# DLRM interaction tower: a new order of each turn on all engines, with grams in pieces of 32 samples and the dense layers two turns behind

## The chip, the cores and the metric

The kernel runs on one core of one Trainium2 chip. Its time is the device time of one execution in microseconds (us). Before the change it is 397.67 us, the median of three runs (397.42 to 406.31).

## What is computed

A batch of 2048 samples has 128 dense features and 26 ids. Each id picks a row of 128 numbers from its own embedding table, so a sample has 27 vectors of length 128. All 351 inner products between different vectors of one sample go, with the dense features, into three dense layers:

```python
e = stack([tbl_0[ids[:, 0]], ..., tbl_25[ids[:, 25]]], axis=1)          # 2048 x 26 x 128
combined = concatenate([dense[:, None, :], e], axis=1)                  # 2048 x 27 x 128
interactions = einsum('bfd,bgd->bfg', combined, combined)
z = concatenate([dense, interactions[:, iu, ju]], axis=1)               # 128 + 351
h = concatenate([z, dense], axis=1)                                     # 607
h = maximum(h @ W_top1 + b_top1, 0)                                     # 512
h = maximum(h @ W_top2 + b_top2, 0)                                     # 256
y = h @ W_top3                                                          # 1
```

## The kernel before

The batch is worked in eight turns `i` of 256 samples. A turn has two halves `h = 2i` and `2i + 1` of 128 samples. Engines run programs of their own, in program order, and meet only through semaphores, so the order in which each `turn(i)` is written is the order of the work.

- **Selects.** The ten smallest tables (1000 rows each) lie in SBUF as a high and a low part (`tab_hi`, `tab_lo`). VectorE (DVE) builds for table `k` eight onehots `[125 x 256]` from the ids (`make_onehot(i, k)`, a ring of 16, so two tables ahead), TensorE (PE) multiplies them with the table (`select(i, k)`, 16 matmuls), and ScalarE (ACT) copies the result into `xt` (`copy_selected`). In turn 0 ACT and DVE also split the tables as they arrive (`split_hi`, `split_lo`).
- **Gathers.** The other 16 tables are gathered row by row by GpSimd (POOL), 16 indirect DMAs per half into `rows_sb`. PE transposes them in five groups per half (`turn_rows(h, g)`: four groups of four rows of features, the last of one; the dense features are the first row), ACT copies each group into `xt` (`copy_turned`). `turn_ps` has two banks, so a group waits for the copy of the group two before.
- **Grams.** `grams(h, b)` takes 64 samples of a half: 64 small matmuls 27 x 27 from `xt` into bank `b` of `gram_ps` (the profile counts two matmul records for each). It waits until all ten selects of the turn and all five groups of the half are copied. DVE copies the bank to `gram_sb` (`copy_gram`), SyncE (SP) writes it to DRAM when the turn's four are there (`write_z`) and reads the 351 products back in the layout of layer 1 (`read_z`, 15 DMAs).
- **Layers.** `split_z` on DVE splits the products into high and low parts; `layer1(i, u)` is 12 matmuls for each of four blocks `u`, `layer2(i, m)` 12 matmuls for each of two, `result(i)` the last layer. ACT applies bias and ReLU, DVE makes the low part of the hidden values (`split_h1`). `split_x` does the same for the dense features.

Before the change, PE's turn `i` is: select 0, grams(2i-1, 0), layer2 of turn i-2, select 1, grams(2i-1, 1), layer2 of i-2, select 2, result(i-2), selects 3 to 9 with the groups of half 2i after selects 3, 5, 7 and 9, then grams(2i, 0), a group, grams(2i, 1), the four layer-1 units of turn i-1 with a group after two and after four of them, and the last two groups. In the last turn the last half is written and read as half turns (`write_half`, `read_half`), and its layer 1 runs chunk by chunk (`last_dense`, `last_chunk`, `last_layer2`).

SP's DMAs run in one queue in program order; a wait in it holds back all that is behind. `SCRATCH` is the buffer (bytes per SBUF partition) for the descriptors of POOL's DMAs.

## Time and profile before

| | us |
|---|---|
| median of three runs | 397.67 |
| the profiled execution | 401.69 |
| its span | 399.9 |
| PE busy | 333.5 |
| DVE busy | 267.8 |
| POOL busy | 254.9 |
| ACT busy | 177.8 |

The span is the stretch that the profile covers; all times of rows count from its start. Turn 0 begins with it, the first selects of turns 1 to 7 begin at about 57, 106, 150, 195, 239, 284 and 327 us, and the grams of the last half stand at 375. A row of the timeline gives a start, a length, the engine, the line and the operation; what stands in square brackets at its end is how long the engine had stood idle before it, and which engine's event ended that. "issue" there means that the profile shows nothing that was waited for. A matmul in a stream starts before the one ahead of it has ended, so lengths of single matmuls add up to more than the time they take.

### The profile page before, as it was taken

The numbers are of one execution on the slowest core, as the hardware profiler recorded it, in microseconds if no ns is written. First come the engines' busy times: TensorE is split into PE (matmuls) and PEld (weight loads), VectorE is DVE, ScalarE is ACT, GpSimd is POOL, SyncE is SP. The second block draws the span as 40 slices with busy tenths as digits, with TensorE's granted clock in tenths as the row PEclk, the third lists the DMA queues.
The fourth block names the chain that finished last, engine by engine and source line by source line (L and its number), as shares of the span: only waits on it lengthen the run. The fifth ranks groups of instructions, "written<-read, shape, count | busy, mean of one in ns | idle before, by whom it ended". The sixth has DMA issues, their size and how long they took to land.

```text
span 399.9 us, 14663 instructions
## 1 busy us (share of the span) xinstructions
PE 333.5 (83%) x6352; PEld 311.2 (78%) x6352; DVE 267.8 (67%) x783; ACT 177.8 (44%) x295; POOL 254.9 (64%) x264
## 2 busy tenths in 40 slices
PE   0867678978899889988899789988899889988666
PEld 0756568867889789987899688987899788987665
DVE  4999589945759576884759666874679565951311
ACT  2354472642625463362625462453535372545304
POOL 6777777777777777777766777577757777300000
PEclk9999999995999999998999999999999899999959
DMA  8998436435253523462253423462243424301020
GB/s 220 261 247 200 134 88 212 117 80 146 54 174 98 149 63 95 151 167 76 54 184 81 150 55 95 141 149 85 79 147 76 142 54 144 109 16 55 16 64 0
DMA packets 34057, 46.26 MB, mean 116 GB/s; under 512 B 20360, under 2 KB 23560, under 8 KB 33993
## 3 DMA queue, kind: packets, MB, share of 16 engines
q1 hardware_dynamic: 25034, 28.44, 24.3%
q0 software_dynamic: 8192, 16.79, 16.0%
q8 instruction: 50, 0.82, 0.8%
q10 hardware_dynamic: 767, 0.09, 0.1%
q14 instruction: 14, 0.11, 0.1%
HBM read 38.21 MB, written 7.09 MB: 113 GB/s over the span
## 4 chain that ended last, share of the span: by engine, by line
PE 70%; ACT 9%; DVE 9%; issue 4%; DMA 4%; SPq 3%; DVEq 0%
PE select_ps L630 33%; PE gram_ps L658 12%; PE mlp_ps L672 8%; PE mlp_ps L684 6%; DVE onehot L518 5%; ACT xt L392 5%; PE turn_ps L645 5%; PE mlp_ps L674 3%; DMA xt<-in_tbl 2%; SPq L256 2%; DVE tab_lo L493 2%; ACT xt L381 1%; DMA late<-z_dram 1%; ACT late L399 1%; PE select_ps L746 1%
## 5 line engine op out<-in xcount | busy, mean ns | idle before, releaser
L353 POOL DMA_INDIRECT rows_sb<-in_tbl,idx x256 | 254.0, 992 | 89.0 <-issue 74.4
L518 DVE TENSOR_SCALAR onehot<-ids_sb,row_ids_f 125x256 fp32r<-125x256 int32 x640 | 195.8, 379 | 28.3 <-PE select_ps L630 27.8
L630 PE MATMUL select_ps<-onehot,tab_hi 125*128 125x256 f32 x640 | 163.7, 294 | 21.3 <-DVE onehot L518 20.2
L630 PE MATMUL select_ps<-onehot,tab_lo 125*128 125x256 f32 x640 | 158.2, 285 | 0.1
L630 PEld LDWEIGHTS select_ps<-onehot,tab_hi 125*128 125x128 f32 x640 | 123.2, 193 | 26.5 <-issue 22.3
L630 PEld LDWEIGHTS select_ps<-onehot,tab_lo 125*128 125x128 f32 x640 | 123.6, 193 | 0.3 <-issue 0.3
L392 ACT COPY xt<-turn_ps 128x512 f32<-128x512 f32 (+1 forms) x80 | 82.5, 1094 | 21.9 <-PE turn_ps L645 21.9
L658 PE MATMUL gram_ps<-xt 128*27 128x27 f32 x4096 | 54.8, 196 | 24.6 <-ACT xt L392 11.7
L658 PEld LDWEIGHTS gram_ps<-xt 128*27 128x27 f32 x4096 | 45.5, 107 | 36.0 <-issue 18.4
L381 ACT COPY xt<-select_ps 128x256 f32<-128x256 f32 x50 | 34.1, 681 | 65.2 <-PE select_ps L630 64.0
L645 PE MATMUL turn_ps<-ident,rows_sb 128*128 128x128 f32 x272 | 42.3, 281 | 10.0 <-ACT xt L392 10.0
L530 DVE COPY gram_sb<-gram_ps 128x432 f32<-128x432 f32 x32 | 19.4, 605 | 41.2 <-PE gram_ps L658 41.2
L645 PEld LDWEIGHTS turn_ps<-ident,rows_sb 128*128 128x128 f32 x272 | 31.8, 143 | 12.3 <-issue 11.9
L565 DVE TENSOR_TENSOR h_lo<-late,h_hi 128x256 fp32r<-128x256 f32 x32 | 13.7, 430 | 28.7 <-ACT h_hi L402 22.9
L385 ACT COPY xt<-select_ps 128x128 f32<-128x128 f32 x30 | 12.7, 423 | 38.2 <-PE select_ps L630 36.7
L399 ACT ACTIVATE late<-mlp_ps,b_sb 128x256 f32<-128x256 f32 x28 | 13.3, 474 | 33.4 <-PE mlp_ps L674 33.4
L672 PE MATMUL mlp_ps<-z_hi,w1z_hi 117*128 117x256 f32 x84 | 26.0, 310 | 0.9 <-DVE z_lo L551 0.9
L672 PE MATMUL mlp_ps<-z_lo,w1z_hi 117*128 117x256 f32 x84 | 24.5, 292 | 0.9 <-issue 0.9
L672 PE MATMUL mlp_ps<-z_hi,w1z_lo 117*128 117x256 f32 x84 | 24.6, 292 | 0.0
L406 ACT ACTIVATE late<-mlp_ps,b_sb 128x256 f32<-128x256 f32 x14 | 6.6, 475 | 34.7 <-PE mlp_ps L684 34.7
L684 PE MATMUL mlp_ps<-h_hi,w_hi 128*128 128x256 f32 x56 | 17.2, 307 | 1.0 <-DVE h_lo L565 1.0
L672 PEld LDWEIGHTS mlp_ps<-z_hi,w1z_hi 117*128 117x128 f32 x84 | 17.0, 202 | 1.2 <-issue 1.0
(82 smaller groups left out, 284.3 us busy)
## 6 DMA issues: line engine op xcount, KB each, us to landing
ids_sb<-in_ids_cols SPq DMA_DIRECT2D x24, 384.0 KB
z_dram<-gram_sb SPq DMA_DIRECT2D x7, 864.0 KB
rows_sb<-in_tbl,idx POOLq DMA_INDIRECT x256
xt<-in_tbl SPq DMA_DIRECT2D x8, 448.0 KB
late<-z_dram SPq DMA_DIRECT2D x84, 26.0 KB
rows_sb<-in_dense SPq DMA_DIRECT2D x16, 64.0 KB
ids_sb<-in_ids_cols SPq DMA_DIRECT2D x8, 128.0 KB
late<-in_w SPq DMA_DIRECT2D x4, 256.0 KB
```

What stands on the lines that cost most here:

```text
L353: gp.indirect_dma_start(out=rows_sb[:, h % 2, f, :], out_offset=None, in_=gathered_tables[f - 1], in_offset=bass.IndirectOffsetOnAxis(ap=i ...
L381: act.copy(xt[:, s:s + 2, :, R + k:R + k + 1].rearrange("d a p f -> d a (p f)"), select_ps[:, bank, 0:COLS].rearrange("d (a p) -> d a p", a=2)
L392: act.copy(xt[:, h % SLOTS, :, g * GROUP:g * GROUP + n].rearrange("d p f -> d f p"), turn_ps[:, t % 2, 0:n * P].rearrange("d (f p) -> d f ...
L399: act.activation(h1[:, u % 2, :], mlp_ps[:, u % 2, 0:COLS], ACT.Relu, bias=b1_sb[:, u:u + 1]).then_inc(mlp_copied, 1)
L518: ins = dve.tensor_scalar(onehot[:, (c0 + c) % RING, :], ids_sb[0:VP, n % 2, k % IDS_PART, :], row_ids_f[:, int(k == NS - 1), r:r + 1], No ...
L530: dve.tensor_copy(dst, gram_ps[:, b, 0:HQ * F].rearrange("p (q g) -> p g q", g=F)).then_inc(gram_copied, 1)
L565: dve.tensor_tensor(h1_lo[:, u, :], h1[:, u % 2, :], h1_hi[:, u, :].bitcast(F32), ALU.subtract).then_inc(h1_lo_ready, 1)
L630: mm = pe.matmul(select_ps[:, s % 2, 0:COLS], tab[:, VAT[k] + r, :], onehot[:, (c0 + c) % RING, :], start=(r == 0 and tab is tab_hi), stop ...
L645: mm = pe.transpose(turn_ps[:, t % 2, m * P:(m + 1) * P], rows_sb[:, h % 2, g * GROUP + m, :], ident[:, :])
L658: mm = pe.matmul(gram_ps[j * QUAD:j * QUAD + F, b, q * F:(q + 1) * F], xt[:, s, p, :], xt[:, s, p, :], start=True, stop=True, tile_positio ...
L672: pe.matmul(o, w[:, c, u, :], z[:, c, :], start=(c == 0 and n == 0), stop=False)
L684: mm = pe.matmul(mlp_ps[:, u % 2, 0:COLS], w[:, c, m, :], h[:, c, :], start=(c == 0 and n == 0), stop=(c == C1 - 1 and n == 2))
```

## The change

All five engine programs get a new order. On PE a turn `i` now begins with grams(2i-2, 1), the last of the turn before, then selects 1 to 9 with, between them: groups 3 and 4 of half 2i-1 after selects 1 and 2; the grams of half 2i-1 in four pieces after selects 3 to 6; the groups of half 2i after selects 4 to 8; the layer-1 units of turn i-2 after selects 4 to 7. Then layer2(i-2, 0), a piece of grams(2i, 0), group 0 of half 2i+1, layer2(i-2, 1), the other piece, group 1, result(i-2), select 0 of the next turn and group 2. A piece is 32 samples, 32 of the 64 matmuls. Layer 1 thus runs two turns behind and not one, and the dense features' split parts get two buffers (`x_hi`, `x_lo`), for which `SCRATCH` is halved. In turn 0 DVE makes the onehots of tables 0 and 1 ahead of the first low parts; the splits of the weights move from the ends of turns 0 and 1 into turn 1, between its onehots. In the last turn layer 1 of turn 6 runs after grams(14, 1), and its layer 2 after the grams of half 15. The count of matmuls is the same.

```diff
-SCRATCH = 8192
+SCRATCH = 4096
+    PIECE = HQ // 2
-        x_hi = sb("x_hi", [P, COLS], F32R)
+        x_hi = sb("x_hi", [P, 2, COLS], F32R)
...
             for i in range(1, TURNS):
+                load_ids(i, 2)
                 load_dense(2 * i + 1)
...
-                load_ids(i, 2)
-                write_z(i - 1)
+                for n in range(3, NPART):
+                    load_ids(i, n)
                 if i < LAST:
                     load_dense(2 * i + 2)
...
-                read_z(i - 1)
-                for n in range(NPART - NPART // 6, NPART):
-                    load_ids(i, n)
+                write_z(i - 1)
                 if i < LAST:
                     load_ids(i + 1, 0)
                     load_ids(i + 1, 1)
+                read_z(i - 1)
+                if i >= 2:
+                    store_y(i - 2)
...
+            def first_turn():
+                make_onehot(0, 0)
+                make_onehot(0, 1)
+                for k in range(NS):
+                    split_lo(k)
+                    if k >= 2:
+                        make_onehot(0, k)
+
             def turn(i):
...
+                if i == 0:
+                    first_turn()
+                else:
+                    make_onehot(i, 2)
+                    copy_gram(2 * i - 2, 1)
+                    make_onehot(i, 3)
+                    if i >= 2:
+                        split_z(i - 2)
+                    for k in range(4, NS):
+                        if i == 1:
+                            weight(k - 4)
+                        make_onehot(i, k)
+                        if k == 5:
+                            copy_gram(2 * i - 1, 0)
+                        if i >= 2 and k in (6, 7, 8, 9):
+                            split_h1(i - 2, k - 6)
+                        if k == 7:
+                            copy_gram(2 * i - 1, 1)
+                    if i == 1:
+                        weight(6)
+                split_x(2 * i)
                 if i < LAST:
                     make_onehot(i + 1, 0)
+                    make_onehot(i + 1, 1)
+                copy_gram(2 * i, 0)
                 split_x(2 * i + 1)
...
+            copy_gram(2 * LAST, 1)
+            split_z(LAST - 1)
+            for u in range(C1):
+                split_h1(LAST - 1, u)
+            copy_gram(2 * LAST + 1, 0)
+            copy_gram(2 * LAST + 1, 1)
             for c in range(ZC):
                 split_half(0, c)
-            copy_gram(2 * LAST + 1, 0)
-            copy_gram(2 * LAST + 1, 1)
...
-            def grams(h, b):
-                pe.wait_ge(turned_copied, (h + 1) * GROUPS)
-                pe.wait_ge(selected_copied, (h // 2 + 1) * NS)
-                if h:
+            def grams(h, b, piece):
+                if b == 0 and piece == 0:
+                    pe.wait_ge(turned_copied, (h + 1) * GROUPS)
+                    pe.wait_ge(selected_copied, (h // 2 + 1) * NS)
+                if h and piece == 0:
                     pe.wait_ge(gram_copied, 2 * h + b - 1)
                 s = h % SLOTS
-                for q in range(HQ):
+                for q in range(piece * PIECE, (piece + 1) * PIECE):
...
             def turn(i):
-                for k in range(NS):
+                if i:
+                    grams(2 * i - 2, 1, 0)
+                    grams(2 * i - 2, 1, 1)
+                else:
+                    select(0, 0)
+                for k in range(1, NS):
                     select(i, k)
...
+                    if i and k in (1, 2):
+                        turn_rows(2 * i - 1, k + 2)
+                    if i and 3 <= k < 7:
+                        grams(2 * i - 1, (k - 3) // 2, (k - 3) % 2)
+                    if k == 4:
+                        turn_rows(2 * i, 0)
...
+                    if i >= 2 and 4 <= k < 8:
+                        layer1(i - 2, k - 4)
+                    if 5 <= k < 9:
+                        turn_rows(2 * i, k - 4)
+                if i >= 2:
+                    layer2(i - 2, 0)
+                grams(2 * i, 0, 0)
                 turn_rows(2 * i + 1, 0)
...
+                if i >= 2:
+                    layer2(i - 2, 1)
+                grams(2 * i, 0, 1)
+                turn_rows(2 * i + 1, 1)
+                if i >= 2:
+                    result(i - 2)
+                if i < LAST:
+                    select(i + 1, 0)
+                    turn_rows(2 * i + 1, 2)
+                else:
+                    grams(2 * i, 1, 0)
+                    grams(2 * i, 1, 1)
+                    for u in range(C1):
+                        layer1(i - 1, u)
+                        if u < 3:
+                            turn_rows(2 * i + 1, u + 2)
```

ACT's program follows PE's order unit by unit (`copy_turned`, `layer1`, `layer2`, `result`, and the weights' high parts in turn 1).

How the rows of the programs moved, at three places. First PE, from the last group of half 2 (`gathered0_4`) at the end of turn 1, where no layer unit of turn 0 stands between; `gram_ps` is a gram, `turn_ps` a group of transposes, and the brackets hold the semaphores that a row waits for. Before:

```order
L645 MATMUL turn_ps<-ident,rows_sb 128x128 [waits turned_copied,gathered0_4]
L658 MATMUL gram_ps<-xt 27x27 [waits gram_copied,selected_copied,turned_copied]
L658 MATMUL gram_ps<-xt 27x27 x63
L645 MATMUL turn_ps<-ident,rows_sb 128x128 [waits turned_copied,gathered1_0,dense_in1]
L645 MATMUL turn_ps<-ident,rows_sb 128x128 x3
L658 MATMUL gram_ps<-xt 27x27 [waits gram_copied,selected_copied,turned_copied]
L658 MATMUL gram_ps<-xt 27x27 x63
L672 MATMUL mlp_ps<-z_hi,w1z_hi 128x256 [waits z_split,x_split,small_in,lo_ready]
```

The same place of the change, from the last matmul of select 9 (select 8 and 9 now stand on either side of that last group):

```order
L645 MATMUL select_ps<-onehot,tab_lo 128x256
L674 MATMUL gram_ps<-xt 27x27 [waits gram_copied,selected_copied,turned_copied]
L674 MATMUL gram_ps<-xt 27x27 x31
L660 MATMUL turn_ps<-ident,rows_sb 128x128 [waits turned_copied,gathered1_0,dense_in1]
L660 MATMUL turn_ps<-ident,rows_sb 128x128 x3
L674 MATMUL gram_ps<-xt 27x27 x32
L660 MATMUL turn_ps<-ident,rows_sb 128x128 [waits turned_copied,gathered1_1]
L660 MATMUL turn_ps<-ident,rows_sb 128x128 x3
L645 MATMUL select_ps<-onehot,tab_hi 128x256 [waits onehot_ready,selected_copied]
```

The gram no longer follows the last group directly, the second gram of half 2 left this place (it comes after the next select), and layer 1 is gone from it.

Second ACT, at the end of turn 2, from the copy of group 3 of half 4 on (`xt<-turn_ps` copies a group, `xt<-select_ps` a select, L399/L402 belong to layer 1, L406 to layer 2). Before:

```order
L392 COPY xt<-turn_ps 128x4x128 [waits turned]
L381 COPY xt<-select_ps 128x256 [waits onehot_used] x2
L392 COPY xt<-turn_ps 128x4x128 [waits turned]
L392 COPY xt<-turn_ps 128x128 [waits turned]
L392 COPY xt<-turn_ps 128x4x128 [waits turned]
L399 ACTIVATE late<-mlp_ps,b_sb 128x256 [waits h1_lo_ready,mlp_ready]
```

And of the change:

```order
L392 COPY xt<-turn_ps 128x4x128 [waits turned]
L381 COPY xt<-select_ps 128x256 [waits onehot_used]
L392 COPY xt<-turn_ps 128x128 [waits turned]
L381 COPY xt<-select_ps 128x256 [waits onehot_used]
L406 ACTIVATE late<-mlp_ps,b_sb 128x256 [waits mlp_ready]
L392 COPY xt<-turn_ps 128x4x128 [waits turned]
L406 ACTIVATE late<-mlp_ps,b_sb 128x256 [waits mlp_ready]
L392 COPY xt<-turn_ps 128x4x128 [waits turned]
```

The copies of the last two groups stood together after the last select; now each stands between two copies of selects, and layer 2 stands where layer 1 stood.

Third DVE, the start of turn 0 (`tab_lo` is the low part of a table). Before:

```order
L493 TENSOR_TENSOR tab_lo<-xt,tab_hi 125x1024 [waits hi_ready,row_ids_f_ready]
L518 TENSOR_SCALAR onehot<-ids_sb,row_ids_f 125x256 [waits ids_in0]
L518 TENSOR_SCALAR onehot<-ids_sb,row_ids_f 125x256 x7
L493 TENSOR_TENSOR tab_lo<-xt,tab_hi 125x1024 [waits hi_ready]
L518 TENSOR_SCALAR onehot<-ids_sb,row_ids_f 125x256 x8
```

And of the change:

```order
L517 TENSOR_SCALAR onehot<-ids_sb,row_ids_f 125x256 [waits ids_in0,row_ids_f_ready]
L517 TENSOR_SCALAR onehot<-ids_sb,row_ids_f 125x256 x15
L492 TENSOR_TENSOR tab_lo<-xt,tab_hi 125x1024 [waits hi_ready] x3
L517 TENSOR_SCALAR onehot<-ids_sb,row_ids_f 125x256 [waits onehot_used]
L517 TENSOR_SCALAR onehot<-ids_sb,row_ids_f 125x256 x3
```

The sixteen onehots of tables 0 and 1 come ahead of the low parts of tables 0, 1 and 2, and these stand together.

## Rows read from the trace of the kernel before

**Rows 1.** The page: busy us, share and instructions of TensorE.

```profile
PE 333.5 (83%) x6352; PEld 311.2 (78%) x6352; DVE 267.8 (67%) x783; ACT 177.8 (44%) x295; POOL 254.9 (64%) x264
```

**Rows 2.** Stretches: length, busy us of each engine, PE clock, DMA share, GB/s.

```profile
0.00:113.84 113.84, 81.85 (x1384) 73.46 (x1388) 85.96 (x229) 51.13 (x77) 85.66 (x93) 0.96 0.59 160
113.84:335.16 221.32, 200.83 (x3978) 189.62 (x3982) 154.70 (x471) 101.86 (x166) 161.88 (x164) 0.98 0.39 112
335.16:399.90 64.74, 50.87 (x1006) 48.09 (x1006) 27.11 (x85) 24.82 (x52) 7.33 (x8) 0.92 0.18 52
```

**Rows 3.** Chain in order of time: start, us; select 1 of turns 2 and 7.

```profile
111.93 1.91 PE select_ps L630 x16
...
333.25 1.91 PE select_ps L630 x16
```

**Rows 4.** Waits of PE: for what, us in total, times, longest.

```profile
PE gram_ps L658 <- ACT xt L392: 11.7, 8, 1.5
PE gram_ps L658 <- issue: 10.2, 11, 2.1
PE turn_ps L645 <- ACT xt L392: 10.0, 8, 1.3
```

**Rows 5.** Timeline of PE, the two grams at the end of turn 4.

```profile
225.49 1.82 PE L658 MATMUL gram_ps<-xt 128*27 128x27 f32 x128 [1.47 <-ACT xt L392]
227.25 0.66 PE L645 MATMUL turn_ps<-ident,rows_sb 128*128 128x128 f32 x4
227.83 0.99 PE L658 MATMUL gram_ps<-xt 128*27 128x27 f32 x94
230.09 0.46 PE L658 MATMUL gram_ps<-xt 128*27 128x27 f32 x34 [1.27 <-issue]
```

**Rows 6.** Timeline of PE, the two grams of the last half.

```profile
374.97 1.27 PE L658 MATMUL gram_ps<-xt 128*27 128x27 f32 x128
378.38 1.27 PE L658 MATMUL gram_ps<-xt 128*27 128x27 f32 x128 [2.14 <-issue]
```

**Rows 7.** The page, DMA queues: packets, MB, share of 16 engines.

```profile
q8 instruction: 50, 0.82, 0.8%
```

**Rows 8.** Groups by line: shapes, count, busy us, mean ns, idle before.

```profile
L392 ACT COPY xt<-turn_ps 128x512 f32<-128x512 f32 (+1 forms) x80 | 82.5, 1094 | 21.9 <-PE turn_ps L645 21.9
...
L551 DVE TENSOR_TENSOR z_lo<-late,z_hi 117x768 fp32r<-117x768 f32 x7 | 6.7, 958 | 0.2
...
L549 DVE CAST z_hi<-late 117x768 fp32r<-117x768 f32 x7 | 3.9, 562 | 13.2 <-DMA late<-z_dram 13.2
...
L504 DVE TENSOR_TENSOR w1z_lo<-late,w1z_hi 117x512 fp32r<-117x512 f32 x3 | 3.2, 1098 | 0.0
```

**Rows 9.** Timeline of DVE in turn 0.

```profile
8.05 2.52 DVE L518 TENSOR_SCALAR onehot<-ids_sb,row_ids_f 125x256 fp32r<-125x256 int32 x8
...
15.30 1.23 DVE L493 TENSOR_TENSOR tab_lo<-xt,tab_hi 125x1024 fp32r<-125x1024 f32 x1 [0.99 <-ACT tab_hi L362]
...
42.85 2.52 DVE L518 TENSOR_SCALAR onehot<-ids_sb,row_ids_f 125x256 fp32r<-125x256 int32 x8
51.04 0.61 DVE L530 COPY gram_sb<-gram_ps 128x432 f32<-128x432 f32 x1 [5.67 <-PE gram_ps L658]
```

**Rows 10.** Timeline of PE, the first matmuls of selects 0 and 1.

```profile
9.46 0.55 PE L630 MATMUL select_ps<-onehot,tab_hi 125*128 125x256 f32 x1 [9.46 <-DVE onehot L518]
...
13.21 0.55 PE L630 MATMUL select_ps<-onehot,tab_hi 125*128 125x256 f32 x1
```

**Rows 11.** POOL: the group of all gathers, and the first in the timeline.

```profile
L353 POOL DMA_INDIRECT rows_sb<-in_tbl,idx x256 | 254.0, 992 | 89.0 <-issue 74.4
...
3.22 1.14 POOL L353 DMA_INDIRECT rows_sb<-in_tbl,idx  x1 [1.59 <-DMA idx<-in_idx]
```

**Rows 12.** Timeline of DVE and ACT, the end of the last half.

```profile
379.70 0.61 DVE L530 COPY gram_sb<-gram_ps 128x432 f32<-128x432 f32 x1 [2.62 <-PE gram_ps L658]
...
382.79 3.12 ACTq L453 DMA_DIRECT2D late<-half_dram  x7
```

## What the change should do to the time: the prediction

> **What bounds the kernel now.** I read the busy table first: TensorE (PE) is busy 83% of the span, more than any other engine [rows 1]. Then three stretches, cut at the end of the second select of turn 2 and of turn 7 [rows 2, 3]. In the middle one, five whole turns, PE is busy 200.8 of 221.3 us, so a turn takes 221.32 / 5 = 44.26 us and PE stands still for about 4 of them. In the first stretch PE is busy only 82 of 114: VectorE (DVE) paces it. The last 64.7 us are the last turn's drain. The wait list says what PE stands still for [rows 4]: once a turn 1.46 us before the first gram (11.7 / 8) for ScalarE (ACT) to copy the last transposed rows, once a turn 1.25 us (10.0 / 8) in the transposes of the second half, which stand back to back and wait for their copies, and 10.2 us in eleven places in the grams where nothing the profile shows was awaited ("issue"). So in the steady turns PE's own program order is the limit, and the order is what the change rewrites.
>
> **What the "issue" gaps are.** In turn 4 a gram runs 128 matmul records, then four transposes, then 94 records, then PE stands for 1.27 us, then the other 34 [rows 5]. At the end two grams stand alone: 128 records in 1.27 us, 2.14 us of nothing, 128 in 1.27 us [rows 6], so 3.41 us from block to block. PE's instructions come through a queue of 50 packets and 0.82 MB, 16 KB each [rows 7]; 6352 matmuls and as many weight loads [rows 1] over 50 are 254 instructions a packet, about 127 pairs, just the distance between the gaps. My reading: a block of 128 pairs takes about 3.4 us to come, and a gram uses one up in 1.3 to 1.8 us. A select of 16 matmuls takes 1.91 us [rows 3], so a block that holds selects or layers never runs dry. The Trainium skill's page "Runtime: NRT & Kernel Launch", section Instruction fetch mechanics, says that instructions come in 16 KiB blocks of 256 through the sequencer's own DMA queue and that this is hidden because dispatch is slower than the fill. Of this the trace agrees on the block (16 KB, 254) and not on the hiding (1.27 and 2.14 us). By that rule the sum below would be 7.5 us longer, 372 us in place of 365.
>
> **The change, turns 2 to 7.** Per turn:
> - The first gram now stands behind select 9 and a layer-2 unit, while the last five transposed groups were made under selects 5 to 9. Their copies (1.09 us each [rows 8]) end before select 8 does; the gram then waits only for the copy of select 9, under the layer-2 unit (12 matmuls, where a select's 16 take 1.91, so about 1.5). The 1.46 us go. Without that cover (turn 1 has no layer-2 unit) about 0.8 stay.
> - The second half's transposes are spread over the end of the turn and selects 1 and 2 of the next, one group between units: the 1.25 us go.
> - Pieces: the two grams that stood together took from 225.49 to 230.55, less 0.6 for the four transposes 4.5 us for 256 records [rows 5]. Spread out they should take 2.54 (at 1.27 per 128 [rows 6]) to 3.64 (at 1.82, the first gram of [rows 5]). Saved 0.9 to 1.9, I take 1.5, since the pieces lie between units that let the queue fill. One gram (2i,1) stays whole, next to two selects.
> - Added: three more places where PE goes into a gram and out again. The trace has no piece of 32. Below it costs nothing; above, 0.4 each, as the first matmul after such a switch starts some 0.2 late on either side. I take 0.2 each, 0.6.
> - The layer units move whole, under selects that ran anyway: same count, same length. Their ACT and DVE parts lie under 3 to 4.5 us of PE work per select, against four copies on ACT (a select's, two of a layer, one of transposes), the longest of them 1.09 [rows 8].
> So 44.26 - 1.46 - 1.25 - 1.5 + 0.6 = 40.65, for five turns 203 us. Ends: 44.26 - 2.71 - 1.9 = 39.6, and 44.26 - 2.71 - 0.9 + 1.2 = 41.8.
>
> Does DVE hold this? Its turn needs ten onehot sets of eight at 2.52 [rows 9], four gram copies at 0.61 [rows 9], one z split (0.56 + 0.96 [rows 8]) and some 3 us of small splits: 32 us of 40.6. In order on DVE, split_z(i-2) now stands ahead of the onehots of select 4, and the copy of a gram ahead of those of selects 6 and 8; walking one turn with these lengths, each onehot set is ready 0.8 to 3 us before PE needs it. On SP the write of z now stands behind the turn's last ids load and a dense load, both long released by then; the 15 reads of z leave behind the next two ids loads, and land about 8 us before that split. The store of a result goes last in SP's turn and waits for nothing later than the next ids load does.
>
> **Turns 0 and 1.** In turn 0 DVE makes a table's low part (1.23) and eight onehots (2.52) per table, from 15.30 to 45.37 for tables 2 to 9, 30.1 us [rows 9]. The change makes the first sixteen onehots before the low parts. They need the ids, there by 8.05 at the latest [rows 9]; I take 7.5. Then 16 onehots 5.0, low part 1.2: 13.8. Only then can PE run select 0, and there those 16 matmuls took 13.21 - 9.46 = 3.75 us [rows 10], half the pace of a later select (1.91): 17.5. ACT makes table 2's high part behind the copy of select 0, 1.8 us for both (each under the 1.09 of [rows 8]): 19.3. So "one-hots first" makes turn 0 later, by 4.0 us. DVE is then through turn 0 at 19.3 + 30.1 = 49.4. What comes back: DVE no longer idles 5.67 us for the first gram [rows 9], and no longer waits for z in turn 1, since layer 1 moved on. DVE work up to the second onehot set of turn 2: 12 sets at 2.52 = 30.2, 4 copies at 0.61 = 2.4, seven weight and three x splits, at most 1.10 each [rows 8], taken together as 8.5: 90.5. The last set of turn 1 is made 6.5 earlier, 84.0; then PE: half a select 1.0, its copy 0.8, two pieces and two groups 2.6 (a group takes at most 0.6 [rows 5], 0.4 taken), select 2.0, group 0.4, gram 1.8, select 2.0: 94.6, where it was 113.8 [rows 2]. Of these 19.2 us some 9.8 are work put off (layer 1 of turn 0, half of its layer 2, a gram, two groups), so the real gain is about 9.
>
> **The end.** From the second select of turn 7: 40.65 less select, group, gram, select (6.2) to the last result unit: 34.4. Gram (14,1) 1.8; now PE waits, since split_z(6) stands behind that gram's copy on DVE: 0.1 + 0.61 + 1.52 + 0.1 = 2.4. Layer 1 of turn 6 with three groups 6.9; the four pieces of half 15 stand together and keep their fetch gap, 1.27 + 2.14 + 1.27 = 4.7 [rows 6]; copy 0.65: 50.9. There the old kernel stood at 380.31 and took 19.6 us more: write, read back, three chunks, last layers [rows 12]. Now ACT issues its seven reads (3.12 us) about 1.1 later, behind layer 2 and result of turn 6, which on PE lie in the time the z write takes anyway. The chunk matmuls may find a higher clock. I take -1.0: 18.6, together 69.5 (67.5 to 72.5), against 64.74 with 9.8 us more work in it.
>
> **Sum.** 94.6 + 203 + 69.5 = 367 us of span, against 399.9. The median of the runs before (397.67) lies 2.2 below this span, so 365.
>
> **Rivals.**
> 1. *Pieces do not help*: the gaps come from the grams themselves and not from blocks that come late, and the 1.5 us a turn stay, 372. For it: the first gram of [rows 5] takes 1.82 with no gap. Against: the 1.27 of [rows 6] and the distance of 128 between gaps. 0.12. (It is also the time by the page's rule above.)
> 2. *DVE's order eats half.* If z, or a gram, comes later than I walked, the onehots queued behind that wait are late and PE waits with them. At 2 us in each of six turns: 377. For it: margins of 0.8 us. Against: 8 us of DVE slack a turn. 0.15.
> 3. *The stalls only move*: PE keeps near 43.5 us a turn, 15 more, and turn 0 loses its 4 again: 384 to 395, within 2% or just outside. 0.08.
> 4. *Slower: gathers become the bound.* GpSimd (POOL) issues 256 gathers; busy 254.0 plus issue 74.4 [rows 11] is 1.283 us each, from 3.22 to 331.6 without waits. PE wants the last rows at 94.6 + 203 + 41 = 338.6; with 2.5 us to land, as long as the last write takes (380.31 to 382.79 [rows 12]), 4.5 us are left, 0.02 us a gather. What POOL itself waits for, that the rows of two halves before are transposed, then lies some 20 us back. The change halves SCRATCH, the buffer that POOL writes descriptors to. If a gather then took 1.43, the gain were gone; above 1.46 it is slower by 2%. No row shows a smaller buffer; in the middle stretch POOL waits only for PE, and all DMA engines are 39% busy [rows 2]. 0.05.
> The Trainium skill's page "DMA: Bandwidth & Descriptors", section SWDGE vs HWDGE vs iDMA, places these descriptor rings in a part of SBUF; with the 16 bytes per descriptor that the page gives, 4096 bytes would be an estimated 256 descriptors, many gathers' worth, which no run here shows.
>
> **Chances.** Forecast 0.60; rivals 0.12, 0.15, 0.08, 0.05. Range: the sum's own ends are 94.6 - 2 + 198 + 67.5 - 2.2 = 356 and 94.6 + 3 + 209 + 72.5 - 2.2 = 377; with rival 2 at 2 to 3 us a turn it reaches 383. A measurement here tells about 2% from no change. Faster by over 2% (under 389.7): 0.87. Within 2%: 0.08. Slower: 0.05.
>
> **What would show it.** Second select of turn 2 ending near 95, of turn 7 near 298. PE's waits for transposed copies gone but for one in turn 0 or 1; "issue" in grams down to about 3 us, most of it in half 15. First low part of table 2 near 19 instead of 15.30. POOL without long waits for PE. Wrong if PE's turn stays above 43, if select waits for onehots after turn 1, or if POOL's pace leaves 1.28.

## The result and the profile after

The changed kernel takes **371.93 us**, the median of four runs (370.49 to 373.39); the kernel before, beside it, 399.9 us (397.42 to 406.31). The ratio is 0.932, 95% interval 0.9228 to 0.9412. I forecast 365 us (356 to 383): the time lies in the range and 7 us above the forecast, and the gain is 28.0 us where 32.7 were forecast. The profiled execution took 373.39 us, its span is 371.6 (399.9 before). All ratios leave out the executions in a slower state, which beside e5 to e8 leaves only three of the eleven of the kernel before (median 400.4 us, where it is 402.7 to 403.1 beside the others), so those four ratios stand some 0.6% higher for the same time, and the experiments are compared by their times.

TensorE's (PE's) row of the page, to set beside [rows 1]:

```profile
PE 329.5 (89%) x6352; PEld 307.6 (83%) x6352; DVE 268.4 (72%) x783; ACT 183.2 (49%) x295; POOL 247.2 (67%) x264
```

PE does the same 6352 matmuls in nearly the same busy time (333.5 before). Of the 28.3 us that the span lost, 24.3 are time in which PE stood still (399.9 - 333.5 = 66.4 before, 371.6 - 329.5 = 42.1 now). The other 4.0 go along with the granted clock, whose mean was 0.966 in the execution before and is 0.990 in this one. The three stretches cut at the same places as [rows 2], the ends of select 1 of turns 2 and 7:

```profile
0.00:96.27 96.27, 69.12 (x1185) 61.80 (x1186) 80.12 (x219) 46.40 (x66) 71.67 (x81) 1.00 0.65 176
96.27:300.65 204.38, 200.82 (x3972) 189.29 (x3971) 157.04 (x475) 106.19 (x166) 155.29 (x162) 1.00 0.42 123
300.65:371.60 70.95, 59.57 (x1199) 56.52 (x1197) 31.28 (x92) 30.65 (x63) 20.28 (x22) 0.95 0.21 60
```

The first is 17.6 us shorter (some of it work put off), the five turns 16.9 us shorter, and PE is busy 98% of them. The last is 6.2 us longer, since it holds the work put off. PE's list of waits, for [rows 4]:

```profile
PE select_ps L645 <- DVE tab_lo L492: 14.1, 1, 14.1
PE select_ps L645 <- DVE onehot L517: 11.4, 12, 1.4
PE gram_ps L674 <- issue: 6.0, 9, 2.2
PE mlp_ps L689 <- DVE z_lo L550: 2.2, 1, 2.2
PE select_ps L772 <- DVE z_lo L559: 1.4, 1, 1.4
PE gram_ps L674 <- ACT xt L381: 0.8, 1, 0.8
```

Both waits for transposed copies (11.7 and 10.0 us) are gone. "issue" in the grams fell from 10.2 to 6.0. Of these, 0.80 us ahead of the first gram of turn 1 are a wait for a copy after all: ScalarE (ACT) ends the copy of select 9 at 86.26, and the gram starts at 86.35. The 0.8 in the last line is the same wait in turn 0. New in the last turn is one wait of 2.2 us for `split_z` of turn 6. In turn 0 VectorE (DVE) shows the price of "one-hots first" (for [rows 9]):

```profile
7.74 4.98 DVE L517 TENSOR_SCALAR onehot<-ids_sb,row_ids_f 125x256 fp32r<-125x256 int32 x16 [5.81 <-DMA ids_sb<-in_ids_cols]
12.65 2.35 DVE L492 TENSOR_TENSOR tab_lo<-xt,tab_hi 125x1024 fp32r<-125x1024 f32 x2
19.46 1.23 DVE L492 TENSOR_TENSOR tab_lo<-xt,tab_hi 125x1024 fp32r<-125x1024 f32 x1 [4.46 <-ACT tab_hi L362]
```

Table 2's low part starts at 19.46 where it started at 15.30. Last, PE's grams of one steady turn, from its timeline (grams of halves 8 and 9):

```profile
206.97 0.74 PE L674 MATMUL gram_ps<-xt 128*27 128x27 f32 x64
209.65 0.74 PE L674 MATMUL gram_ps<-xt 128*27 128x27 f32 x64
213.78 2.71 PE L674 MATMUL gram_ps<-xt 128*27 128x27 f32 x128
222.91 0.94 PE L674 MATMUL gram_ps<-xt 128*27 128x27 f32 x64
225.88 0.74 PE L674 MATMUL gram_ps<-xt 128*27 128x27 f32 x64
230.48 0.93 PE L674 MATMUL gram_ps<-xt 128*27 128x27 f32 x64
235.32 0.82 PE L674 MATMUL gram_ps<-xt 128*27 128x27 f32 x64
```

Two pieces make a gram in 1.5 to 1.75 us. The gram that stayed whole takes 2.71 us here, with no gap that the trace would call a wait.

### The profile page after: what moved, and what is told of

It is laid out like the page before. It is cut to its first block, busy times and chain, and to the rows that moved or that the text cites. A ratio compares the mean times of both kernels' runs of the same rounds, so it can differ in the third digit from the quotient of the medians.

```text
span 371.6 us, 14646 instructions
## 1 busy us (share of the span) xinstructions
PE 329.5 (89%) x6352; PEld 307.6 (83%) x6352; DVE 268.4 (72%) x783; ACT 183.2 (49%) x295; POOL 247.2 (67%) x264
## 4 chain that ended last, share of the span: by engine, by line
PE 73%; DVE 15%; DMA 4%; issue 3%; ACT 3%; SPq 0%; ACTq 0%; DVEq 0%
PE select_ps L645 34%; PE gram_ps L674 12%; DVE onehot L517 11%; PE mlp_ps L689 9%; PE turn_ps L660 7%; PE mlp_ps L701 5%; DMA ids_sb<-in_ids_cols 3%; PE mlp_ps L691 3%; DVE tab_lo L492 2%; ACT xt L392 1%; PE gram_ps L783 1%; PE mlp_ps L708 1%; ACT xt L381 1%; ACT tab_hi L362 1%; PE select_ps L772 1%
## 5 line engine op out<-in xcount | busy, mean ns | idle before, releaser
L353 POOL DMA_INDIRECT rows_sb<-in_tbl,idx x256 | 246.4, 962 | 79.3 <-issue 76.2
L517 DVE TENSOR_SCALAR onehot<-ids_sb,row_ids_f 125x256 fp32r<-125x256 int32 x640 | 198.9, 382 | 14.6 <-DMA ids_sb<-in_ids_cols 10.3
L645 PE MATMUL select_ps<-onehot,tab_hi 125*128 125x256 f32 x640 | 166.9, 297 | 25.6 <-DVE tab_lo L492 14.1
L392 ACT COPY xt<-turn_ps 128x512 f32<-128x512 f32 (+1 forms) x80 | 86.8, 1085 | 28.9 <-PE turn_ps L660 27.2
L674 PE MATMUL gram_ps<-xt 128*27 128x27 f32 x4096 | 56.4, 193 | 8.7 <-issue 6.0
L660 PE MATMUL turn_ps<-ident,rows_sb 128*128 128x128 f32 x272 | 44.6, 280 | 0.0
L399 ACT ACTIVATE late<-mlp_ps,b_sb 128x256 f32<-128x256 f32 x28 | 13.3, 474 | 34.7 <-PE mlp_ps L691 34.7
L689 PEld LDWEIGHTS mlp_ps<-z_lo,w1z_hi 117*128 117x128 f32 x84 | 16.8, 200 | 0.0
L689 PEld LDWEIGHTS mlp_ps<-z_hi,w1z_lo 117*128 117x128 f32 x84 | 16.8, 200 | 0.0
```

The lines of the kernel that those rows point to most:

```text
L353: gp.indirect_dma_start(out=rows_sb[:, h % 2, f, :], out_offset=None, in_=gathered_tables[f - 1], in_offset=bass.IndirectOffsetOnAxis(ap=i ...
L392: act.copy(xt[:, h % SLOTS, :, g * GROUP:g * GROUP + n].rearrange("d p f -> d f p"), turn_ps[:, t % 2, 0:n * P].rearrange("d (f p) -> d f ...
L399: act.activation(h1[:, u % 2, :], mlp_ps[:, u % 2, 0:COLS], ACT.Relu, bias=b1_sb[:, u:u + 1]).then_inc(mlp_copied, 1)
L517: ins = dve.tensor_scalar(onehot[:, (c0 + c) % RING, :], ids_sb[0:VP, n % 2, k % IDS_PART, :], row_ids_f[:, int(k == NS - 1), r:r + 1], No ...
L645: mm = pe.matmul(select_ps[:, s % 2, 0:COLS], tab[:, VAT[k] + r, :], onehot[:, (c0 + c) % RING, :], start=(r == 0 and tab is tab_hi), stop ...
L660: mm = pe.transpose(turn_ps[:, t % 2, m * P:(m + 1) * P], rows_sb[:, h % 2, g * GROUP + m, :], ident[:, :])
```

## The experiments

All edits are to the changed kernel, but for the one on SCRATCH. The runs came in three groups, each on another chip: c_after to e3, e5 to e8, e9 to e12. The kernel before stood beside each of them, with a median of 404.0 to 404.3 us; the unaltered changed kernel stood only in the first.

| run | median us (range) | to before, 95% interval | to unaltered, us |
|---|---|---|---|
| c_after, unaltered | 373.49 (369.48 to 375.19) | 0.924 (0.919 to 0.929) | |
| e1_lo_first | 369.13 (367.11 to 369.93) | 0.915 (0.911 to 0.919) | -4.4 |
| e2_whole | 384.14 (382.55 to 385.16) | 0.952 (0.947 to 0.957) | +10.7 |
| e3_small_scratch (before) | 405.32 (401.15 to 407.63) | 1.001 (0.996 to 1.006) | |
| e5_z_first | 370.67 (367.15 to 372.7) | 0.929 (0.919 to 0.939) | -2.8 |
| e6_late_groups | 377.10 (375.14 to 377.35) | 0.943 (0.931 to 0.955) | +3.6 |
| e7_ids_early | 373.83 (372.0 to 378.01) | 0.937 (0.924 to 0.949) | +0.3 |
| e8_cut_first | 369.71 (366.84 to 370.91) | 0.925 (0.916 to 0.934) | -3.8 |
| e9_three | 362.27 (359.77 to 364.66) | 0.900 (0.894 to 0.905) | -11.2 |
| e10_tail | 365.02 (362.64 to 368.93) | 0.904 (0.897 to 0.911) | -8.5 |
| e11_no_cover | 384.58 (382.68 to 385.9) | 0.953 (0.947 to 0.959) | +11.1 |
| e12_bunch | 382.96 (382.14 to 386.44) | 0.950 (0.944 to 0.956) | +9.5 |

The last column is a difference of medians. One kernel's runs spread over some 5 us, so it is good to about 2 us. The start alone shifts a trace by up to 2 us: select 0 of turn 0 begins at 13.9 to 15.8 us in kernels that have the same order there.

**The unaltered kernel once more.** 

> The changed kernel once more, unaltered, beside the kernels below. Expected again near 0.932 of before (some 372 us), with the profiled span within 1 us of 371.6; the others are compared with this run. If it comes out 2 us or more away from that, differences under 2 us below tell nothing.

It came out 1.6 us above the first measurement. Its span is 373.4, 1.8 us above and not within 1.

**Turn 0 in the old order.**

```diff
-                make_onehot(0, 0)
-                make_onehot(0, 1)
                 for k in range(NS):
                     split_lo(k)
-                    if k >= 2:
-                        make_onehot(0, k)
+                    make_onehot(0, k)
```

> The changed kernel, but in turn 0 VectorE makes its low parts and one-hots in the order of before (low part k, then one-hot k). My theory: the one-hots at the front delay the first low part of table 2 by 4.2 us (19.46 against 15.30) and with it all of turn 0, so this edit ends select 1 of turn 2 near 92.5 instead of 96.27 and gives 3 to 4 us back: about 368 us, with table 2's low part near 15.3. Rival: a later wait takes it up (the ids of turn 2, which SyncE issues behind the weights and the first pairs' write, or the gathers, which do not start earlier): then select 1 of turn 2 ends near 96 as now and the time is 371 to 372 us.

Measured: 4.4 us less. Table 2's low part starts at 15.07 and select 1 of turn 2 ends at 91.99, 4.3 us earlier. Nothing later takes it up. This part of the change costs what the prediction charged it with (4.0).

```profile
15.07 1.22 DVE L492 TENSOR_TENSOR tab_lo<-xt,tab_hi 125x1024 fp32r<-125x1024 f32 x1 [0.57 <-ACT tab_hi L362]
```

**Grams in one piece, same places.**

```diff
-                    if i and 3 <= k < 7:
-                        grams(2 * i - 1, (k - 3) // 2, (k - 3) % 2)
+                    if i and k in (4, 6):
+                        grams(2 * i - 1, (k - 3) // 2, 0)
+                        grams(2 * i - 1, (k - 3) // 2, 1)
...
                 grams(2 * i, 0, 0)
+                grams(2 * i, 0, 1)
...
-                grams(2 * i, 0, 1)
```

> The changed kernel with every gram in one piece: both pieces of a quarter directly behind each other (after selects 4 and 6, and behind the first unit of layer 2), all else in its place. Theory of instruction arrival: a whole gram takes 128 pairs of instructions at once, faster than they arrive, so each of the three grams a turn that were cut goes from about 1.6 us to 2.0 to 2.2 us, 0.4 to 0.6 us each: 8 to 13 us over seven turns, near 381 us, with the time charged to issue ahead of the gram line up from 6.0 us to 15 us or more. Rival: the cut is worth nothing, since fetch is hidden and the gain came from the spread transposes and layers alone: 371 to 373 us, issue unchanged.

Measured: 10.7 us more. So the cut is worth over a third of the change's 28 us, and the rival "pieces do not help" falls. Of the 11.4 us that the span grew, 8.3 lie in the grams (71.0 against 62.7 us, each gram taken from its first matmul to the start of what follows). "issue" shows only a part of that, since most of it makes the gram's records slower and opens no gap. The rest lies in PE's list as a later first select (0.5) and as longer waits for one-hots (1.1), for copied selects (1.1) and for instructions in the transposes (0.8). PE's waits, and three of its whole grams:

```profile
PE gram_ps L674 <- issue: 8.9, 14, 2.1
```

```profile
190.48 1.91 PE L674 MATMUL gram_ps<-xt 128*27 128x27 f32 x128
200.05 1.83 PE L674 MATMUL gram_ps<-xt 128*27 128x27 f32 x128
...
221.31 2.46 PE L674 MATMUL gram_ps<-xt 128*27 128x27 f32 x128
```

The queue itself agrees that it is instructions that come late. In the changed kernel's first trace the packets of the queue of [rows 7] around the last grams lie in the half-microsecond slices from 330.0, 333.5 and 337.0 us, and from 349.0 and 352.5: 3.5 us apart, near the 3.4 us a block that the prediction read off the gaps. PE's two longest gaps in grams (1.40 us up to 336.00 and 2.16 up to 351.73) lie between them.

**The smaller descriptor buffer alone, in the kernel before.**

```diff
-SCRATCH = 8192
+SCRATCH = 4096
```

> The kernel before with the scratch of the software DMA rings halved as in the change (SCRATCH 4096), nothing else altered. My theory: no difference from before (ratio 0.995 to 1.005), a gather stays at 1.28 us. Rival (gathers become the bound): fewer descriptors in the ring make a gather wait for the one before it; a gather then takes 1.4 us or more, and the time rises by 2% or more.

Measured: no difference. A gather's pace is (250.3 + 75.0) / 256 = 1.271 us (1.283 before):

```profile
L353 POOL DMA_INDIRECT rows_sb<-in_tbl,idx x256 | 250.3, 978 | 92.8 <-issue 75.0 <-PE turn_ps L645 16.3 <-DMA idx<-in_idx 1.6
```

**Turn 6's split ahead of a gram's copy.**

```diff
-            copy_gram(2 * LAST, 1)
             split_z(LAST - 1)
+            copy_gram(2 * LAST, 1)
```

> The changed kernel, but at the end VectorE splits the last whole turn's pairs (split_z of turn 6) ahead of the copy of gram (14,1), not behind it. My theory: TensorE's 2.19 us wait before the first unit of layer 1 goes, and with it some or all of the slow matmuls right behind it (first unit 2.28 us where a later one takes 1.32): 2.2 to 4.5 us less than the unaltered changed kernel (ratio to before 0.924), so 0.913 to 0.919. Rival: the end is set by the pairs' way through DRAM (VectorE waits 4.4 us for the first chunk of the last half), or the instructions for the last grams do not arrive sooner either; then under 1 us is won.

Measured: 2.8 us less. The trace has two prices. The stretches of the unaltered kernel are PE's wait for that split, the first layer-1 unit with the work behind it, and the rest of layer 1:

```profile
336.35:338.54 2.19, 0.00 (x0) 0.00 (x1) 2.03 (x3) 0.00 (x0) 0.00 (x0) 0.68 0.28 103
338.54:342.31 3.77, 3.77 (x17) 3.77 (x18) 0.00 (x0) 0.77 (x2) 0.00 (x0) 0.50 0.22 73
342.31:347.88 5.57, 5.57 (x43) 5.44 (x41) 1.28 (x3) 4.27 (x8) 0.00 (x0) 0.85 0.18 28
```

Behind a gap of 1.40 us in the gram and this wait of 2.19 us PE runs for 3.77 us at a granted clock of 0.50, the lower of its two levels (1.2 GHz), where a matmul takes 0.41 us and not 0.28. With the edit the wait is gone, the clock stays at 1.00, and the same work takes 6.85 us and not 9.34:

```profile
334.98:341.83 6.85, 6.85 (x58) 6.72 (x57) 1.88 (x4) 4.88 (x9) 0.00 (x0) 1.00 0.23 77
```

The wait cost 2.2 us and the clock behind it 2.5, 4.7 in these two executions. The gap in the gram is still there with the edit (1.39 us), and alone it did not lower the clock. The other traces agree: layers 1 and 2 of turn 6 take 10.1 us together in the two traces without the wait (this and e9), and 12.5 to 13.1 in the nine with it. The medians show only 2.8. The trace is of this kernel's quickest execution (367.15 us, mean granted clock 0.999); three of its six have a mean of 0.991 or less, where the unaltered kernel's have 0.985 to 0.995. So some executions lose the clock without this wait too, and where they do is not shown.

**First half's transposes where they stood.**

```diff
-                    if k == 4:
-                        turn_rows(2 * i, 0)
-                    if 5 <= k < 9:
-                        turn_rows(2 * i, k - 4)
+                    if k in (3, 5, 7, 9):
+                        turn_rows(2 * i, (k - 3) // 2)
...
+                turn_rows(2 * i, 4)
```

> The changed kernel, but the transposes of a turn's first half stand where they stood before: groups 0 to 3 behind selects 3, 5, 7 and 9, group 4 right behind, with ScalarE's copies likewise; all else as changed. My prediction put 1.46 us a turn on the last transposed copy ahead of the first gram. Theory: the layer-2 unit that now stands there (1.6 us) covers most of it wherever the groups are, so only turn 1, which has no such unit, pays the 1.5 us and the others 0.3 to 0.5 us: 2 to 4 us more than the unaltered changed kernel, ratio 0.929 to 0.935. Rival: spreading the groups is what removed the wait; then 1.4 us a turn come back, 10 to 12 us, ratio 0.949 to 0.954.

**The same, with the layer-2 unit behind the gram piece.**

```diff
-                if i >= 2:
-                    layer2(i - 2, 0)
                 grams(2 * i, 0, 0)
+                if i >= 2:
+                    layer2(i - 2, 0)
```

> The changed kernel with the transposes of a turn's first half where they stood before (behind selects 3, 5, 7, 9 and then group 4), and besides, the first layer-2 unit behind the gram's first piece, not ahead of it. With the late groups alone the time was 3.6 us above the unaltered changed kernel (377.1), and TensorE waited for a last transposed copy in two turns only. Theory: the layer-2 unit is what hides that copy; without it the wait returns in every turn, 1.2 to 1.5 us in each of the six turns 2 to 7: 384 to 387 us, with 10 to 12 us of waits for that copy in all. Rival: the cover is not what matters, the copies came earlier for another reason: within 2 us of 377.

Measured: 3.6 us more with the groups late, 11.1 more with the cover gone too. The waits for the last transposed copy, first with late groups, then without the cover:

```profile
PE gram_ps L673 <- ACT xt L392: 2.9, 2, 1.5
```

```profile
PE gram_ps L673 <- ACT xt L392: 11.8, 8, 1.5
```

The second is the line of [rows 4] again: eight waits, 11.8 us. So the layer-2 unit hides the copy in turns 2 to 7 though the groups stay late: between result units a turn takes 40.8 us with late groups, 42.3 with the cover gone too, and 40.6 in the unaltered kernel. (Of the 3.6 us, 1.2 are a later first select in that execution.) Early groups without the cover are in no run for these turns. Turns 0 and 1 of the unaltered kernel show that case: there the gram waits 0.8 us, for the copy of select 9, where with late groups it waits 1.47.

**Second half's transposes back to back.**

```diff
-                turn_rows(2 * i + 1, 0)
                 if i >= 2:
                     layer2(i - 2, 1)
                 grams(2 * i, 0, 1)
-                turn_rows(2 * i + 1, 1)
+                turn_rows(2 * i + 1, 0)
+                turn_rows(2 * i + 1, 1)
+                if i < LAST:
+                    turn_rows(2 * i + 1, 2)
...
-                    turn_rows(2 * i + 1, 2)
```

> The changed kernel with the second half's first three groups of transposes back to back, behind the second gram piece, instead of one between each two units; ScalarE's copies likewise. My prediction gave the spreading of these groups 1.25 us a turn. Theory: a group's four transposes take 0.6 us on TensorE and their copy 1.1 us on ScalarE, so with two banks the third group waits for the first's copy, 0.7 to 1.2 us in each of seven turns: 378 to 382 us, the waits standing in the list as transposes waiting for ScalarE. Rival: the next select and the gram behind it would have waited for instructions anyway, so the wait is taken up there: 373 to 375 us.

Measured: 9.5 us more, above what the theory gave. The wait is there, seven times 0.9:

```profile
PE turn_ps L660 <- ACT xt L392: 6.4, 7, 0.9
```

Five turns, from the result unit of turn 2 to that of turn 7, take 41.8 us each and not 40.6. The last of them ran at a granted clock of 0.96; the four at 1.00 take 41.6 for 40.6, so 1.0 a turn. The result unit of turn 2 itself starts 6.1 us later than in the unaltered kernel (136.3 for 130.2): 1.7 are a later first select in this execution, 2.7 the three waits up to there, and 1.5 a gap for instructions in the gram at the end of turn 1:

```profile
91.86 0.52 PE L674 MATMUL gram_ps<-xt 128*27 128x27 f32 x39 [1.48 <-issue]
```

**The next turn's ids ahead of the pairs' write.**

```diff
+                if i < LAST:
+                    load_ids(i + 1, 0)
                 write_z(i - 1)
                 if i < LAST:
-                    load_ids(i + 1, 0)
                     load_ids(i + 1, 1)
```

> The changed kernel, but SyncE issues the load of the next turn's first ids ahead of the write of the pairs instead of behind it. In the changed kernel VectorE stands 2.34 us at the first one-hots of turn 2 for these ids, which my prediction had not seen. Theory: the wait is due to the issue order and goes; select 1 of turn 2 ends 1.5 to 2.3 us earlier (96.3 to about 94.3) and the whole is as much faster, ratio 0.918 to 0.920. Rival: the transfer itself is late in a crowded stretch (DMA engines 65% busy), the wait stays above 1.5 us, and the time moves by less than 0.5 us.

Measured: no difference, and my theory falls. DVE's wait in turn 2 is gone, but PE is no earlier: of the two gram pieces at the end of turn 1 the second now waits 1.49 us for instructions, where it ran at once in the unaltered kernel (the 0.80, the copy of select 9, is in both).

```profile
86.20 0.84 PE L675 MATMUL gram_ps<-xt 128*27 128x27 f32 x64 [0.80 <-issue]
87.56 0.35 PE L675 MATMUL gram_ps<-xt 128*27 128x27 f32 x21
89.40 0.56 PE L675 MATMUL gram_ps<-xt 128*27 128x27 f32 x43 [1.49 <-issue]
```

Select 0 of turn 2 starts at 90.30, where it started at 89.19 in the unaltered kernel's trace. Of five traces with this same program on PE (the two unaltered ones, e1, e5 and this) only this one has the gap of 1.49, so it is not shown that the edit brought it. But the trace of the unaltered kernel shows that there was little to win: there PE had its last group behind it and could have started select 0 at 88.81, 0.4 us sooner, and the select itself took 0.2 longer. Of DVE's 2.34 us PE lost some 0.6.

**The whole gram cut as well.**

```diff
                 if i:
-                    grams(2 * i - 2, 1, 0)
                     grams(2 * i - 2, 1, 1)
...
                 if i < LAST:
+                    grams(2 * i, 1, 0)
                     select(i + 1, 0)
```

> The changed kernel with the one gram that it left whole (the second quarter of a turn's first half, 2.0 to 3.1 us at the start of the next turn) cut as well: its first 32 samples stand ahead of select 0 of the next turn, the second 32 where the whole stood. Theory of instruction arrival: two pieces with a select between take 1.4 to 1.7 us together instead of 2.0 to 3.1: 0.5 to 1.4 us a turn, 3.5 to 10 us in all, ratio 0.900 to 0.915, and the time charged to issue in grams falls to that of half 15 (3.5 us). Rival: this place is fed by what the pieces ahead leave over, so the gaps move into them or into the transposes, and less than 2 us is won.

Measured: 3.8 us less, the low end. The time charged to issue did not fall, against the theory: it is 6.3 us, 3.9 of them in the last two halves and 1.3 in one piece in turn 1. The piece ahead of the select takes 1.24 us and that behind it 1.00 where the whole took 2.71 (turn 5):

```profile
208.63 0.88 PE L674 MATMUL gram_ps<-xt 128*27 128x27 f32 x64
210.24 1.24 PE L674 MATMUL gram_ps<-xt 128*27 128x27 f32 x64
213.95 1.00 PE L674 MATMUL gram_ps<-xt 128*27 128x27 f32 x64
```

A turn goes from 40.6 to 39.7 us. Three pieces within 6.3 us still outrun the instructions a little.

**Three edits together.** Turn 0 in the old order, turn 6's split first, and the whole gram cut.

> The changed kernel with three edits together: low parts and one-hots of turn 0 in the order of before, the last whole turn's pairs split ahead of the copy of gram (14,1), and gram (2i,1) cut in two around select 0. Alone they gave 4.4, 2.8 and 3.8 us against the unaltered changed kernel (373.5). Theory: they lie in different stretches and add up: 361 to 365 us. Rival: TensorE gets ahead of the gathers, whose last one starts at 326.4 and which have almost no idle time; then TensorE waits for gathered rows in the last half, and 3 us or more of the sum are lost: 366 us or more.

Measured: 362.27 us, 11.2 less; the three alone gave 4.4 + 2.8 + 3.8 = 11.0. They add up, as far as such differences can tell. This is the best version, a ratio of 0.900 to before.

**Besides, the last half's grams between layer-1 units.**

```diff
                     grams(2 * i, 1, 0)
+                    turn_rows(2 * i + 1, 2)
                     grams(2 * i, 1, 1)
+                    turn_rows(2 * i + 1, 3)
                     for u in range(C1):
                         layer1(i - 1, u)
-                        if u < 3:
-                            turn_rows(2 * i + 1, u + 2)
+                        if u == 0:
+                            turn_rows(2 * i + 1, 4)
+                        if u == 1:
+                            grams(2 * i + 1, 0, 0)
+                            grams(2 * i + 1, 0, 1)
+                        if u >= 2:
+                            grams(2 * i + 1, 1, u - 2)
...
-            grams(2 * LAST + 1, 0, 0)
-            grams(2 * LAST + 1, 0, 1)
-            grams(2 * LAST + 1, 1, 0)
-            grams(2 * LAST + 1, 1, 1)
```

ACT's copies follow, and DVE copies gram (15,0) behind the low part of unit 1 instead of behind all four.

> The three edits of the run before this one, and besides, the grams of the last half no longer stand together behind layer 1 of turn 6: all transposes of half 15 stand ahead of layer 1's second unit, and the four gram pieces lie behind units 1, 2 and 3. Theory of instruction arrival: the gap of 2.1 us between the two grams of half 15 goes, since layer units (15 matmuls in 1.9 us) let the blocks come in; the gram is ready earlier, and the write and read of the pairs start earlier: 2 to 3.5 us less than the run with the three edits. Rival: rows of half 15 are wanted before they are gathered, so TensorE waits there instead, or the gap only moves into gram (14,1): under 1 us.

Measured: no gain, a miss. The median is 2.7 us above that without this edit, but 0.9 without the two longest of its runs (368.31 and 368.93), so a loss is not shown. The gaps of 1.30 and 2.16 us in the grams of the last two halves became 0.88 and 0.82, but PE now runs into the gathers, and layer 2 into DVE's last `split_h1`:

```profile
PE gram_ps L674 <- issue: 3.6, 5, 0.9
PE turn_ps L660 <- DMA rows_sb<-in_tbl,idx: 1.9, 1, 1.9
...
PE mlp_ps L701 <- DVE h_lo L566: 0.8, 1, 0.8
```

Half 15's fourth group was wanted at 328.97 and came 1.94 us later. The rival's mechanism is right, and in these two traces it took more than the whole gain: layer 2 starts at 342.20, where it started at 339.96.

## Why the prediction was right, and where its sizes were off

The forecast's story held: PE's own order was the limit, and the change took out the waits that the prediction named, where it named them. The time missed by 7 us because several terms were mis-sized, most of them as too small. No run undoes by itself the move of layer 1 to two turns behind or the new order on SP. The runs that undo the other moves on PE and DVE give 10.7 (e2) + 11.1 (e11) + 9.5 (e12) - 4.4 (e1) = 26.9 us against the 28.0 of the whole change, each good to about 2.

- **The wait for the last turned copy (1.46) and that in the second half's transposes (1.25).** Gone, as said; 0.8 stays in each of turns 0 and 1, which have no layer-2 unit, where I had said one. e11 brings the first back to the tenth (11.8 against 11.7). e6 shows that the cover alone removes it. e12 brings 0.9 to 1.0 of the second back.
- **Pieces (1.5 a turn) and switches (+0.6 a turn).** Both mis-sized, and they cancel. Over the five turns the four grams took 7.96 us a turn before and take 7.42 now, each from its first matmul to the start of what follows (7.13 in the turn of the seven rows above), so 0.54 is saved. The pieces are as fast as hoped, 0.67 to 0.91, but the gram left whole takes 2.64 to 3.41 and not 1.8. So "issue" in the grams is 6.0 and not about 3. The switches cost nothing that can be seen: 44.26 - 1.46 - 1.25 - 0.54 = 41.01, and a turn measures 40.6 between result units. By the cut at select 1 it is 204.38 / 5 = 40.88 for my 40.65.
- **The Trainium skill's rule** (page "Runtime: NRT & Kernel Launch", section Instruction fetch mechanics: the fill of instruction blocks is hidden behind dispatch) would have made the time 372 us, and 371.9 was measured. The number agrees, the rule does not: cutting the grams is worth 10.7 us (e2) and cutting the fourth 3.8 more (e8), which could not be if the fill were hidden here.
- **Turns 0 and 1 (94.6).** 96.27. The 4.0 us of "one-hots first" are right (4.2 in the trace, 4.4 by e1). Mis-sized is the walk at the end of turn 1: select 9 ends 0.55 later than I had it, two pieces with two groups take 2.84 and not 2.6, gram (2,1) 2.15 and not 1.8, the two selects 2.37 and 2.18 and not 2.0. My later idea that DVE's wait for ids did it falls with e7.
- **The end (69.5).** 70.95. I had the wait for `split_z` (2.4, measured 2.19) and the gap between the last two grams (2.14, measured 2.16). I did not have the clock: layer 1 of turn 6 with its groups takes 9.34 and not 6.9, of which 2.5 come from the half clock behind that wait. Gram (14,1) takes 2.87 for 1.8, with a gap of 1.40 us inside. Against that PE was at the last result unit 1.8 us sooner than I had it (333.25 against 300.65 + 34.4).
- **From span to median (-2.2).** This step failed. I took the distance of one profiled execution from the median of three runs as a constant. With more runs the median of before is 399.9, just its span, and the changed kernel's lies 0.3 above its span. That is 2.5 of the 7 us; the three stretches give 1.7 + 1.4 + 1.45 (in the second the sum had 203).
- **The rivals.** "DVE's order eats half": PE waits for one-hots twelve times, eleven of them in turns 0 and 1, the last 0.62 us in turn 2. That is one of the signs that I had named for being wrong, but a single wait and not 2 us a turn. "The stalls only move": they did not, 40.9 us a turn. "Gathers become the bound": the smaller buffer changes nothing (e3), and after e9 PE is fast enough for the gathers to be next (e10), as the 4.5 us of slack that the prediction worked out said.

## What to carry to other kernels

A run of matmuls much shorter than others, 128 in a row here, can outrun the arrival of its own instructions; cut it and put longer units between the pieces, and judge it by the length of the run of records and not by "issue" alone. A copy that another engine must make can be hidden by a unit that does not need it, placed ahead of the one that does: where the producer stood then made 0.2 us a turn here. Price a wait on TensorE with the clock that may fall behind it (2.2 us of wait, 2.4 to 3.0 of clock here), and before moving work earlier look at what engine off the path has the least slack.

## What the runs showed of the hardware that was not expected

- A wait of 2.19 us behind a gap of 1.40 us cost 2.5 us more by the clock: granted 0.50 for the next 3.77 us. The gap between the grams of half 15 did the same in some executions and not in others, and its length does not tell which. Behind 1.93 to 2.65 us layer 2 runs at full pace in five of the traces with the wait for `split_z` (24 matmuls in 3.14 us behind 2.16 us in the changed kernel's first trace). Behind 2.03 to 2.38 us it takes 4.6 in the other four, among them the second trace of that kernel; in e8 the granted clock was 0.63 there, behind this gap:

```profile
346.57 0.86 PE L674 MATMUL gram_ps<-xt 128*27 128x27 f32 x80 [2.38 <-issue]
```

- Late instructions mostly show as slow records, not as gaps: whole grams cost 8.3 us more, and only 2.9 us more were charged to "issue".
- A long wait on one engine can cost the one behind it little: DVE stood 2.34 us for ids, and PE lost some 0.6 us by it.
